# When ScalarE empties a shared PSUM bank, and where setup work sits, in a fused attention and expert block

### What is the reference?

```python
mod = (silu(c) @ wmod)                     # 6 rows of 256 for each of 4 batches: sa, ca, ga, sb, cb, gb
h = layernorm(x) * (1 + ca) + sa           # x: 4 x 1024 x 256
k = exp(1j * (h @ Wk) * 10)                # Wk, Wv: 256 x 1024, 16 heads of 64
v = h @ Wv
rotors = exp(1j * t * freqs)
out_pos   = real(cumsum(v * rotors) * conj(rotors)) / sqrt(t)
out_assoc = real(cumsum(v * conj(roll(k, 1))) * k) / sqrt(t)
x = x + ga * ((out_pos * g_pos + out_assoc * g_assoc) @ Wo)
h2 = layernorm(x) * (1 + cb) + sb
x = x + gb * moe(h2)                       # router, top 2 of 16, capacity, silu(gate) * up, down
```

### What was edited?

Five parts. (1) The markers and `tp_free` go: TensorE waits for the semaphore of the bank's previous use itself, and ScalarE empties the bank right after the sines of the next unit, ahead of `round_turns` and `copy_odd_values`; the second turned-back half moves from block 4 to block 2, the first norm's transposes from blocks 2 and 3 to 3 and 4. (2) The modulation rows, nine sets that were made in units 0 to 2, are spread over units 0, 1, 2, 5, 6, 7, 8 and 10, the later five through the bank TP; the sine tables, their angles and VectorE's work on the rows are spread likewise. (3) Wk and Wv are loaded, and Wk is scaled, in halves. (4) The sums carried from the first window to the second are rotated by ScalarE, unit by unit, with five small instructions in place of two, and GpSimd's rotation for all blocks at the end of the group goes. (5) Waits follow.

```diff
-        MOD_STEP = {0: (0, 1, 2, 3), 1: (4, 5), 2: (6, 7, 2 * B)}
+        MOD_STEP = {0: (0, 1), 1: (2,), 2: (3,)}
+        MOD_TP = {5: 4, 6: 5, 7: 6, 8: 7, 10: 2 * B}
-        WVT_AT = (4, 5, 6, 7)
-        TAB_AT = {0: (4, 5), 1: (6, 7)}
-        ANGLE_AT = {0: (5, 6), 1: (7,)}
+        WVT_AT = (5, 6, 7, 8)
+        TAB_AT = {0: (4,), 1: (5,), 2: (6,), 3: (7,)}
+        ANGLE_AT = {0: (5,), 1: (6,), 2: (7,)}
...
-            if cb in (2, 3) and g + 1 < NG:
-                found.append(("ln1", g + 1, cb - 2))
+            if cb in (3, 4) and g + 1 < NG:
+                found.append(("ln1", g + 1, cb - 3))
...
+            if u in MOD_TP:
+                found.append(("mod", MOD_TP[u]))
-            if u == CB:
+            if u == CB + 1:
                 found.append(("fix",))
...
-            if cb in (1, 4) and g >= 2:
-                found.append(("back", g - 2, cb // 4))
+            if cb in (1, 2) and g >= 2:
+                found.append(("back", g - 2, cb - 1))
...
-            sp.dma_start(wk[:, :, :], wk_d.rearrange("(k p) n -> p k n", p=P)).then_inc(wk_in, 16)
-            sp.dma_start(wv[:, :, :], wv_d.rearrange("(k p) n -> p k n", p=P)).then_inc(wv_in, 16)
+            for n in range(2):
+                cols = slice(n * CH // 2, (n + 1) * CH // 2)
+                sp.dma_start(wk[:, :, cols], wk_d.rearrange("(k p) n -> p k n", p=P)[:, :, cols]).then_inc(wk_in[n], 16)
+                sp.dma_start(wv[:, :, cols], wv_d.rearrange("(k p) n -> p k n", p=P)[:, :, cols]).then_inc(wv_in[n], 16)
+                sp.wait_ge(wk_in[n], 16)
...
                 for what in tp_uses(u):
-                    wait(pe, tp_free, TP_USE[what])
+                    pe.wait_ge(*emptied(TP_ORDER[TP_ORDER.index(what) - 1]))
...
             for u in range(NU):
                 g, b, w, cb = unit(u)
-                if u in MOD_STEP:
-                    for i in MOD_STEP[u]:
-                        copy_modulation(i)
                 if u + 1 < NU:
                     trigs(u + 1)
                 if u in TAB_AT:
                     for m in TAB_AT[u]:
                         table(m)
                 save_carries(u)
-                if u == CB - 1:
-                    window_turns()
+                if u in MOD_STEP:
+                    for i in MOD_STEP[u]:
+                        copy_modulation(i)
+                empty_bank(u)
                 if u + 2 < NU:
                     round_turns(u + 2)
                 if u + 1 < NU:
                     copy_odd_values(u + 1)
                 if cb == 1 and g + 1 < NG:
                     ln_apply(xa, xa, rs1, sh1, rstd1_done, 2 * (g + 2), xn_done)
-                empty_bank(u)
                 if cb == 5 and g:
                     ln_apply(xn2, xr, rs2, sh2, rstd2_done, 2 * g, h2n_done)
-                save_sums(u)
+                carry_sums(u)
...
-                    act.activation(psave[:, cb, 0:2].unsqueeze(2), sums_p[:, s, :, HW - 1:HW], ACT.Copy)
-                    act.activation(psave[:, cb, 2:3], sums_p[:, s, 0, HW - 1:HW], ACT.Copy).then_inc(psaved, 1)
+                    wait(act, carried_sum, n)
+                    act.activation(pturn[:, 0:1], im, ACT.Copy, scale=sin)
+                    act.activation(pturn[:, 1:2], re, ACT.Copy, scale=sin)
+                    act.activation(pturn[:, 2:3], im, ACT.Copy, scale=cos).then_inc(turned, 1)
+                    act.wait_ge(turned, n + 1)
+                    wait(act, spos_done, (NW * b - 1) * CB + cb + 1)
+                    act.activation(pcar[:, cb, 0:1], re, ACT.Identity, scale=cos, bias=pturn[:, 0:1])
+                    act.activation(pcar[:, cb, 1:2], pturn[:, 1:2], ACT.Identity, scale=-1.0,
+                                   bias=pturn[:, 2:3]).then_inc(carried_sum, 1)
...
-            MOD_WORK = {2: ((GA, 0), (GA, 1)), 3: ((GA, 2), (GA, 3)), 4: ((CB1, 0),),
-                        5: ((GB, 0), (GB, 1)), 6: ((GB, 2), (GB, 3))}
+            MOD_WORK = {3: ((GA, 0),), 4: ((GA, 1),), 5: ((GA, 2),), 6: ((GA, 3),), 9: ((CB1, 0),),
+                        10: ((GB, 0),), 11: ((GB, 1),), 12: ((GB, 2),), 13: ((GB, 3),)}
...
-                if w == 0 and cb == CB - 1:
-                    turn_carry(b)
```

More of the change, by code:

```diff
@@ L130, in adaln_block @@
         sfix_t = sb("even_fix_tmp", [P, CB])
[L131 to L134, removed]
+        pturn = sb("position_sums_turned", [P, 3])
         pcar = sb("position_carry", [P, CB, 2])
@@ L246, in adaln_block @@
         MISC = TP
-        MOD_STEP = {0: (0, 1, 2, 3), 1: (4, 5), 2: (6, 7, 2 * B)}
+        MOD_STEP = {0: (0, 1), 1: (2,), 2: (3,)}
+        MOD_TP = {5: 4, 6: 5, 7: 6, 8: 7, 10: 2 * B}
         LAG = 3
-        WVT_AT = (4, 5, 6, 7)
-        TAB_AT = {0: (4, 5), 1: (6, 7)}
-        ANGLE_AT = {0: (5, 6), 1: (7,)}
+        WVT_AT = (5, 6, 7, 8)
+        TAB_AT = {0: (4,), 1: (5,), 2: (6,), 3: (7,)}
+        ANGLE_AT = {0: (5,), 1: (6,), 2: (7,)}
         def S(names):
             return [sem(n) for n in names.split()]
-        (c_in, wmod_in, wmodr_in, wk_in, wv_in, wo_in, small_in, freq_in, xa_in, xr_in, egu_in, elate_in, x2_out, h2_out) = S(
-            "c_in wmod_in wmodr_in wk_in wv_in wo_in small_in freq_in xa_in xr_in egu_in elate_in x2_out h2_out")
+        (c_in, wmod_in, wmodr_in, wo_in, small_in, freq_in, xa_in, xr_in, egu_in, elate_in, x2_out, h2_out) = S(
+            "c_in wmod_in wmodr_in wo_in small_in freq_in xa_in xr_in egu_in elate_in x2_out h2_out")
+        wk_in = [sem(f"wk_in{n}") for n in range(2)]
+        wv_in = [sem(f"wv_in{n}") for n in range(2)]
         (odd_done, vcopy_done, back_mm) = S("odd_done vcopy_done back_mm")
@@ L307, in unit, with carried_by, emptied @@
             return g, g // NW, g % NW, cb
[L309 to L316, removed]
+        def carried_by(u):
+            return sum(1 for i in range(u + 1) if unit(i)[2] < NW - 1)
+        def emptied(what):
+            if what[0] == "ln1":
+                return hT_done, KT * what[1] + what[2] + 1
+            if what[0] == "ln2":
+                return h2T_done, KT * what[1] + what[2] + 1
+            if what[0] == "back":
+                return h2_done, 2 * what[1] + what[2] + 1
+            if what[0] == "router":
+                return lg_copied, what[1] + 1
+            if what[0] == "wvT":
+                return wvT_done, what[1] + 1
+            if what[0] == "mod":
+                return modr_copied, what[1] + 1
+            return fix_done, 1
         def tp_uses(u):
@@ L338, in tp_uses @@
             return found
-        TP_USE = bank_uses()
-        tp_free = sem("transpose_bank_free")
+        TAIL_USES = [("ln2", NG - 2, 1), ("back", NG - 2, 0), ("back", NG - 2, 1), ("router", NG - 2)]
+        TP_ORDER = [("ln1", 0, 0), ("ln1", 0, 1)] + [what for u in range(NU) for what in tp_uses(u)] + TAIL_USES
         def pipeline(eng, step, lag):
@@ L468, in modulation_rows @@
                 b, n = i % B, i // B
-                wait(pe, modr_copied, i - 1)
+                bank = WO + i % 2 if i < B else TP
+                if i < B:
+                    wait(pe, modr_copied, i - 1)
                 if i == 2 * B:
@@ L472, in modulation_rows @@
                         for k in range(KT):
-                            last = nc.tensor.matmul(ps[:, WO, j * B:(j + 1) * B], wmod[:, k, 3 * D + j * P:3 * D + (j + 1) * P],
+                            last = nc.tensor.matmul(ps[:, bank, j * B:(j + 1) * B], wmod[:, k, 3 * D + j * P:3 * D + (j + 1) * P],
                                                     csT[:, k, :], start=(k == 0), stop=(k == KT - 1))
@@ L477, in modulation_rows @@
                 for k in range(KT):
-                    last = nc.tensor.matmul(ps[:, WO + i % 2, :], csb[:, k, b, :],
+                    last = nc.tensor.matmul(ps[:, bank, :], csb[:, k, b, :],
                                             wmod[:, k, 2 * D + n * 512:2 * D + (n + 1) * 512],
@@ L558, in transpose_bank @@
                         transpose_wv(what[1])
+                    elif what[0] == "mod":
+                        modulation_rows(what[1])
                     else:
@@ L566, in turns_of_keys @@
                     wait(pe, hT_done, KT * (g + 1))
+                if u == CB // 2:
+                    pe.wait_ge(wk_scaled, 2)
+                    pe.wait_ge(wv_in[1], 16)
                 wait(pe, r_done, u)
@@ L589, in _ @@
             pe.wait_ge(wk_scaled, 1)
-            pe.wait_ge(wv_in, 16)
+            pe.wait_ge(wv_in[0], 16)
             turns_of_keys(0)
@@ L603, in _ @@
                     pe.wait_ge(wo_in, 32)
-                    pe.wait_ge(modr_copied, 2 * B + 1)
+                    pe.wait_ge(modr_copied, B)
                 transpose_bank(u)
@@ L608, in _ @@
             project_out(NU - 3)
-            pe.wait_ge(tp_free, len(TP_USE))
+            pe.wait_ge(*emptied(TP_ORDER[-5]))
             transposes(xn2, 1, tp2_done)
@@ L613, in _ @@
             for n in range(2):
-                pe.wait_ge(tp_free, len(TP_USE) + 1 + n)
```

(29 more changed lines are left out.)

38 lines of the change are left out of this document (11 added, 27 removed).

### What does the profiler show before the change?

The page is one execution under the profiler, slowest core; times in us unless marked ns, Lnnn a source line. Parts: engine busy times, 40 slices in busy tenths (PEclk is TensorE's granted clock), DMA queues, the critical chain, the costliest instruction groups (busy, mean ns, idle before and its releaser), DMA issues.

```text
span 946.7 us, 11714 instructions
## 1 busy us (share of the span) xinstructions
PE 723.6 (76%) x2530; PEld 434.1 (46%) x2531; DVE 650.5 (69%) x1219; ACT 395.0 (42%) x999; POOL 692.1 (73%) x684
## 2 busy tenths in 40 slices
PE   3887788879688788688798687035999999999900
PEld 2344454445355444454465355023566566565600
DVE  2499979989989898899898884994222222222258
ACT  3664444545535445435455231061333333333343
POOL 6579779978988989889889881043777777778610
PEclk9979999989999999999999776556999999999965
DMA  5323000201203003003011023932222222222277
GB/s 194 117 90 111 1 0 23 89 24 33 79 23 112 1 23 111 1 23 112 23 46 44 23 89 112 339 104 78 79 82 84 84 84 87 83 83 89 73 273 276
DMA packets 57997, 80.50 MB, mean 85 GB/s; under 512 B 7840, under 2 KB 45728, under 8 KB 57952
## 3 DMA queue, kind: packets, MB, share of 16 engines
q1 hardware_dynamic: 48256, 59.27, 18.4%
q0 software_dynamic: 7584, 20.72, 7.1%
q10 hardware_dynamic: 2112, 0.01, 0.1%
HBM read 48.66 MB, written 31.33 MB: 84 GB/s over the span
## 4 chain that ended last, share of the span: by engine, by line
PE 48%; POOL 22%; issue 12%; DVE 10%; DMA 4%; ACT 2%; DVEq 1%; SPq 1%; POOLq 0%; ACTq 0%
PE ps L680 15%; POOL position_heads L1427 9%; PE ps L696 7%; PE ps L498 7%; PE ps L569 6%; POOL head_parts L1433 5%; PE ps L578 5%; POOL position_heads L1419 4%; POOL egu L1411 2%; DMA attention_weights<-in_L_attn_Wv_dram 2%; PE ps L672 2%; PE ps L688 2%; DVE trig L1296 2%; PE ps L530 1%; PE ps L478 1%
## 5 line engine op out<-in xcount | busy, mean ns | idle before, releaser
L680 PE MATMUL ps<-egu,xgT 128*128 x316 | 152.5, 605 | 2.1 <-issue 1.1
L1419 POOL TENSOR_TENSOR position_heads<-egu,rotor_tables 128x1024 f32<-128x1024 f32 x64 | 140.2, 2190 | 18.9 <-DVE egu L1081 10.4
L1427 POOL TENSOR_TENSOR position_heads<-position_heads,egu 128x1024 f32<-128x1024 f32 x63 | 148.6, 2359 | 5.2 <-DVE egu L1102 5.2
L569 PE MATMUL ps<-egu,attention_weights 128*128 128x512 f32 x256 | 135.1, 654 | 22.4 <-DVE turns L1038 19.4
L498 PE MATMUL ps<-attention_weights,head_parts 128*128 128x256 f32 x512 | 136.3, 414 | 13.7 <-DVE xr_and_h L1031 9.1
L1343 DVE TENSOR_TENSOR head_parts<-head_parts,ps 128x256 f32<-128x256 f32 x79 | 33.3, 421 | 145.1 <-ACT head_parts L935 145.1
L578 PE MATMUL ps<-egu,attention_weights 128*128 128x512 f32 x256 | 122.5, 601 | 0.0
L498 PEld LDWEIGHTS ps<-attention_weights,head_parts 128*128 128x128 f32 x512 | 103.0, 208 | 35.5 <-DVE xr_and_h L1031 11.3
L1411 POOL TENSOR_TENSOR egu<-egu,rotor_tables 128x512 f32<-128x512 f32 x64 | 77.8, 1216 | 37.8 <-ACT egu L791 32.5
L1541 POOL DMA_INDIRECT y_scratch<-xr_and_h,row_indices x79 | 79.2, 1003 | 25.3 <-issue 19.3
L1537 POOL DMA_INDIRECT xa<-h_scratch,row_indices x79 | 78.8, 997 | 20.6 <-issue 14.3
(11 more groups left out here) (208 smaller groups left out, 1295.1 us busy)
## 6 DMA issues: line engine op xcount, KB each, us to landing
y_scratch<-xgT SPq DMA_DIRECT2D x8, 1024.0 KB, 6.5
egu<-y_scratch SPq DMA_DIRECT2D x16, 512.0 KB, 8.4
xa<-in_L_attn_x_dram SPq DMA_DIRECT2D x8, 512.0 KB, 7.8
xr_and_h<-in_L_attn_x_dram SPq DMA_DIRECT2D x8, 512.0 KB, 4.5
egu<-in_L_ffn_gate_w_dram SPq DMA_DIRECT2D x16, 256.0 KB, 5.2
egu<-in_L_ffn_up_w_dram SPq DMA_DIRECT2D x16, 256.0 KB, 5.5
x_scratch<-xr_and_h SPq DMA_DIRECT2D x8, 512.0 KB, 3.3
rotor_tables<-in_L_ffn_down_w_dram SPq DMA_DIRECT2D x4, 1024.0 KB, 11.8
```

Source lines behind the costliest of these rows:

```text
L569: last = nc.tensor.matmul(ps[:, U, :], wk[:, k, cb * P:(cb + 1) * P], hT[:, g % 2, k, :], start=(k == 0), stop=(k == KT - 1))
L680: last = nc.tensor.matmul(ps[:, 2 + (s - 1) % 2, :], xgT[:, k, (s - 1) % 4, :], egu_v[:, ds(e, 1), k, :], start=(k == 0), stop=(k == KT - 1))
L1419: gp.tensor_tensor(heads_p[:, :, :].rearrange("p r (par i) -> p r par i", par=2), sums_p[:, s, :, :].unsqueeze(2).to_broadcast([P, 2, 2, HW]),
L1427: gp.tensor_tensor(heads_p[:, :, :], heads_p[:, :, :], heads_a[:, u % 2, :, :], ALU.add).then_inc(added_done, 1)
```

### What were the times without the change?

| what | before |
|---|---|
| median of three | 947.93 us |
| the profiled execution, its own time | 948.44 us |
| its span | 946.7 us |
| PE busy, share of the span | 723.6 us, 76% |
| DVE busy | 650.5 us, 69% |
| ACT busy | 395.0 us, 42% |
| POOL busy | 692.1 us, 73% |
| DVE busy of 70 us, 310 to 380 us | 62.35 us |
| POOL busy of 70 us, 310 to 380 us | 63.17 us |
| PE busy of 70 us, 310 to 380 us | 56.88 us, granted clock 0.95 |
| ACT busy of 70 us, 310 to 380 us | 35.37 us |
| PE waits ended by an emptying marker (lines 742, 768, 784 and 810) | the five largest 16.2, 10.3, 9.0, 9.0 and 8.7 us in total |

### What was expected?

The prediction took a ring of in-order engines to bound the attention half, with TensorE waiting for the transpose bank. It summed 947.9 - 19 (bank) - 3 (rotation) - 7 (start) = 919 us, range 904 to 936.

### Did it help?

New time over old: 0.9891, so faster.

| | before | changed |
|---|---|---|
| median | 947.65 us (944.32 to 948.8, 4 runs) | 936.65 us (935.43 to 938.51, 4 runs) |
| ratio | | 0.9891, 95% interval 0.986 to 0.9922 |
| span of the profiled execution | 946.7 us | 936.6 us |
| VectorE's `turns` 3 starts at | 56.39 us | 49.96 us |
| `turns` 9 | 112.73 us | 118.27 us |

The kernel is 11.0 us faster, 1.1%. The last five rows are the starts of one VectorE instruction, `turns(n)`, which runs once for each unit, read from the two timelines. Units count from 0. They are the best ruler of this kernel: the changed kernel is 6.4 us ahead at `turns` 3, 14.6 us behind at 15, 16.6 us behind at 19 and 7.0 us ahead at 63, the last. So three stretches have to be explained, and not one difference of 11 us.

A forecast was written before the change was run, and what follows sets the result against it.

The forecast's parts named there:

- The steady groups: Attention half: 3 us of 4.9 lost per group come back, 19 us over six and a half groups; carry rotation 3 us more.
- The cause given: Steady groups: TensorE waits for the transpose bank, emptied behind the odd values' copy; emptying in TensorE's order saves 19 us.
- The rotation's 3 us: GpSimd's carry rotation leaves the kernel, about 1 us per batch, or 3 us saved.
- The start: Sixth angle moved to the next unit brings first products 8 us sooner, half weights 2 us; net 7 us after payback.
- behind four modulation copies: At the start VectorE waits 7.83 us for a table, since ScalarE's unit 1 sines begin at 38.03 us behind these copies.
- Units 5 to 10 pay part of it back: Modulation rows and transposed Wv follow each other in one bank, costing some 3 us in all.
- in its idle time: ScalarE gains three small instructions at 0.19 us in 32 units, 18 us of work that its idle time absorbs.
- keeps its time: The expert half of the kernel takes as long as before.
- The strongest way to the other side: Emptying before rounding and rotation before sines put 18 us on the chain, bank gains nothing, start's 7 us lost: 966 us.

### Why was the prediction right in its direction and wrong in its size?

The prediction said 919 us, 904 to 936; it was 936.65 us. The main cause of the measured outcome: the steady groups gained 23.6 us, about what was forecast, and 21.0 us of it were lost again in units 3 to 15 by the spreading of the modulation rows. With the rows made in units 0 to 2 again, and their copies ahead of the sines, that stretch took 28.2 us less and the kernel 21.1. Half of this is one wait: the spread rows go into a PSUM bank that another job of the same unit, a part of the transposed Wv, has just filled. The ruler here is `turns`, the VectorE instruction that runs once for each unit, counted from 0.

- **The steady groups, forecast at 3 us of 4.9 lost per group and 3 us more for the rotation, 22 us in all: held.** From `turns` 19 to 63, five and a half groups, the changed kernel gained 23.6 us (16.6 behind to 7.0 ahead); a group fell from 64.9 to 61.2 us, and TensorE's waits for the bank between 240 and 510 us from 45.0 us to none. The cause given, the place of the emptying in ScalarE's order, was somewhat over half of it. With the emptying alone moved back behind the odd values, in a kernel without the loss in units 3 to 15, 13.3 us were lost again between `turns` 19 and 63, and the kernel took 12.4 us more; the forecast had 19. The rotation's 3 us measured 2.4 between the same `turns`. The rest lies among the dropped markers and the moved jobs and was not taken apart, so that the total came out near the forecast is in part luck.
- **The start, forecast at 8 us by moving the sixth angle and 2 us by half weights: held at first.** The first products came at 33.94 us and not at 42.12, and the first key matmuls 1.6 us earlier (20.14 and 21.77). At `turns` 3 it was 6.4 us, with one set of key turns at the lower clock in that execution (3.78 us, in the kernel before 1.98 behind the same wait of 1.41). But "behind four modulation copies" was the wrong reason for VectorE's wait: with all four copies put back in front of ScalarE's sines, these began at 36.10 us (38.03 before the change), and still the first products came at 31.60 us and `turns` 3 at 48.59. What stayed in that kernel was the angle and table moved a unit later and the weights in halves; these two were not tried apart.
- **"Units 5 to 10 pay part of it back ... some 3 us in all" is the step that failed.** This is the term for two jobs that follow each other in one bank. From `turns` 3 to 15 the kernel before took 107.0 us and the changed one 128.0, a loss of 21.0 us where 3 were forecast. The prediction put no price on a wait for another engine's program order. TensorE cannot start the second job until ScalarE has emptied the first. ScalarE has that copy behind its copy of the odd values, which needs the values that TensorE makes just before, behind its five rotation instructions and behind the next unit's sines; and TensorE's next values come only behind the second job. TensorE stood 6.71, 3.65, 3.75 and 3.65 us, and a round of this ring took 13 us and not 7.1. Copying the transposed Wv ahead of the sines gave 14.6 us of the stretch back, all of it before `turns` 9. With the rows made in units 0 to 2 again the stretch took 99.8 us and the kernel 915.55 us. Of this difference of 28.2 us, 14.6 are that copy, 4.4 the wait in unit 2 (next point), and 9.2 were not taken apart. Without this one part the change would have come in below the forecast of 919 us.
- **Unit 2 holds the same fault once more.** TensorE asked there for the copies of rows 0 to 3, which now stood behind sines and a table: 5.71 us idle, and then 3.75 us for key turns that took 1.88 us in quiet units. With this wait moved one unit later, beside the transposed Wv copied first, the kernel took 919.69 us, 9.6 us less than with that copy alone; 4.4 us of it stand between `turns` 3 and 15, and 1.7 us of the lead in the profiled executions stand already ahead of the edit. The prediction did not look at this wait.
- **ScalarE's rotation "in its idle time" held for the steady groups alone.** The prediction priced three more instructions at 0.19 us. Of the five new ones four take 0.28 us busy and one 0.39, and from the first start to the next sines it is 1.16 us. In units 5 to 8 they stand in the ring. With the rotation given back to GpSimd, units 3 to 15 took 9.7 us less: some 2.6 us in shorter waits, some 4.3 as TensorE's matmuls between them ran at the higher clock, and 2.5 before `turns` 4. Yet the whole kernel took only 2.4 us less, and the two intervals overlap.
- **The expert loads were in no term of the sum.** The change moves them to the second group. Their 16 issues take 11.5 us of the queue, the rows of x for the fourth group stand behind them, and VectorE waits 2.49 us. In four of the five faster kernels with this order it waits 3.9 to 5.1 us. With the loads in the first group again, in the kernel with the rows in units 0 to 2, the wait was gone, and the median fell by 4.6 us.
- **The expert half "keeps its time": nearly.** Behind the last turns the changed kernel is 3.1 us shorter, 2.1 of it in the last projection, by the granted clock.
- **The strongest way to the other side, 966 us**, supposed that the new place of the emptying and of the rotation in ScalarE's order puts 18 us on the chain and that the bank gains nothing. The bank did gain. The rotation ahead of the next sines did cost time while the ring stood. But the larger cost was what stands ahead of the emptying, and that path did not have it.

On the clock the rows say this: the mean granted clock between 80 and 100 us fell from 0.93 to 0.77, and four matmuls of modulation rows took 3.78 us behind waits of 3.75 and 6.71 us and 2.61 behind one of 3.65, but 1.98 behind the fourth wait, of 3.65 us too. In two other kernels (the one with the transposed Wv copied first and nothing else, and the one with GpSimd's rotation) they took 1.98 us in six of the seven units whose waits were 2.0 to 3.1 us. The Trainium skill, in "TensorE: Matmul & The Clock Gate", section "What's actually happening", states that the array's clock passes a gate that a monitor sets by how busy the array has been, with 1.2 and 2.4 GHz as its two levels; the near doubling from 1.98 to 3.78 us agrees. So a wait on TensorE can cost more than its own length, and its length alone does not say whether it will.

The Trainium skill, in "Perfetto Trace Analysis", section "Optimization Strategy", says that the same gap coming back through a stretch can mean that SBUF or PSUM lacks room for the next tile. The trace agrees: the gap before the modulation matmuls, 3.65, 3.75 and 3.65 us in three units in a row, was that of one PSUM bank with two jobs.

### What carries over to other kernels?

Two jobs in one buffer within one round are not the sum of their times: between them stands all that the emptying engine has ahead of its copy in program order. Before spreading work over rounds, follow each new use of a buffer to the instruction that frees it, and what that one waits for; if it leads back to the engine that is waiting, price a round of the ring and not the job. And when a gain is forecast for the steady part and a small cost for the start, measure both with one instruction that recurs in every round, since the sum alone hides that both were large.

### What did the runs show of the hardware beyond that?

- ScalarE's one-element copy with a scale read from memory took 0.28 us busy; the same small copy without one 0.19. Two such copies with a scale from memory in a row started 0.18 to 0.19 us apart. The Trainium skill, in "ScalarE: Activation LUTs", section "Rules for kernel authors", budgets about 0.3 us for each activation with a bias read from memory. The one here with a bias from memory and a constant scale took 0.28 us, which agrees; the 0.39 us of the one that reads both from memory is above that.
- Waits shorter by 0.7 to 1.0 us (2.7 to 3.1 where they were 3.65 and 3.75) went with 1.98 us for the same four matmuls where they took 2.61 and 3.78. The length of the wait alone does not decide it: in the changed kernel two waits of 3.65 us were followed by 2.61 and by 1.98 us, and with the transposed Wv copied first and the row wait in unit 3, waits of 2.25 and 2.00 us were followed by 2.52 and 3.54 us.
- Sixteen loads issued in a row took SyncE's queue 11.5 us (178.97 to 190.47), and a load behind them landed 7.7 us after its issue.
